# Adaptive layer norm with a sign-weight product: the sum of squares over four partition groups goes from a TensorE product to a DRAM buffer and back

**Profile.** The page is one execution under the profiler, slowest core; times in us unless marked ns, Lnnn a source line. Parts: engine busy times, 40 slices in busy tenths (PEclk is TensorE's granted clock), DMA queues, the critical chain, the costliest instruction groups (busy, mean ns, idle before and its releaser), DMA issues.

```text
span 1212.3 us, 20908 instructions
## 1 busy us (share of the span) xinstructions
PE 1194.9 (99%) x6368; PEld 1025.6 (85%) x6369; DVE 997.3 (82%) x1311; ACT 902.2 (74%) x1802; POOL 186.6 (15%) x136
## 2 busy tenths in 40 slices
PE   6999999999999999999999999999999999999998
PEld 5888888888888888888888888888888888888887
DVE  7888888888888888888888888887888888888886
ACT  6677777777777777777777777777777777777773
POOL 0111111111111111111111111111111111111111
PEclk9999999999999999999999999999999999999999
DMA  7223322332332332233233223323323322332331
GB/s 278 70 105 112 130 104 104 132 110 104 120 122 104 108 134 104 104 127 115 104 117 125 104 104 134 108 104 123 119 104 113 129 104 104 132 110 104 121 122 69
DMA packets 41723, 140.65 MB, mean 116 GB/s; under 512 B 6385, under 2 KB 7410, under 8 KB 41714
## 3 DMA queue, kind: packets, MB, share of 16 engines
q1 hardware_dynamic: 39632, 140.53, 32.4%
q10 hardware_dynamic: 2082, 0.01, 0.1%
HBM read 73.41 MB, written 67.11 MB: 116 GB/s over the span
## 4 chain that ended last, share of the span: by engine, by line
PE 95%; DVE 2%; ACT 1%; issue 1%; DMA 1%; POOL 0%; SPq 0%; DVEq 0%; ACTq 0%
PE big_ps L308 76%; PE h_ps L278 18%; DMA w_rows<-in_L_ffn_weight 1%; DVE signT L433 0%; DVE h L387 0%; PE var_ps L288 0%; ACT hw L230 0%; DVE lo L403 0%; DVE sq_turn L409 0%; ACT hi L222 0%; DVE xs L395 0%; ACT w_sign L243 0%; DVE scaled L498 0%; DVE ys L376 0%; PE big_ps L330 0%
## 5 line engine op out<-in xcount | busy, mean ns | idle before, releaser
L308 PE MATMUL big_ps<-signT,hi 128*128 128x512 f32 x2064 | 651.8, 396 | 2.1 <-DVE signT L433 2.1
L308 PE MATMUL big_ps<-signT,lo 128*128 128x512 f32 x2064 | 638.9, 390 | 0.0
L308 PEld LDWEIGHTS big_ps<-signT,lo 128*128 128x128 f32 x2064 | 387.7, 188 | 84.1
L308 PEld LDWEIGHTS big_ps<-signT,hi 128*128 128x128 f32 x2064 | 378.3, 188 | 74.5 <-DVE signT L433 2.3
L230 ACT ACTIVATE hw<-h,lnw_t 128x128 f32<-128x128 f32 x1024 | 314.2, 390 | 135.6 <-DVE h L387 135.6
L572 POOL TENSOR_TENSOR rstd<-var_eps,neg_half 128x1 f32<-128x1 f32 x128 | 185.5, 1449 | 983.4 <-DVE var_own L425 976.6
L403 DVE TENSOR_TENSOR lo<-hw,hi 128x1024 fp32r<-128x1024 f32 x129 | 158.0, 1225 | 151.3 <-ACT hi L222 151.3
L278 PEld LDWEIGHTS h_ps<-subj_w,xc 128*128 128x128 f32 x2048 | 249.3, 192 | 9.9
L278 PE MATMUL h_ps<-subj_w,xc 128*128 x2048 | 249.9, 275 | 0.0
L207 ACT ACTIVATE x_copy<-xs 128x1024 f32<-128x1024 f32 x128 | 135.3, 1057 | 140.4 <-DMA xs<-in_x 140.4
L387 DVE TENSOR_TENSOR h<-h_ps,bias_dev 128x1024 f32<-128x1024 f32 x128 | 156.5, 1222 | 30.0 <-PE h_ps L278 30.0
(11 more groups left out here) (33 smaller groups left out, 136.3 us busy)
## 6 DMA issues: line engine op xcount, KB each, us to landing
xs<-in_x SPq DMA_DIRECT2D x128, 512.0 KB, 3.7
out<-ys SPq DMA_DIRECT2D x127, 512.0 KB, 2.9
w_rows<-in_L_ffn_weight SPq DMA_DIRECT2D x8, 512.0 KB, 8.0
subj_w<-in_L_cond_weights SPq DMA_DIRECT2D x1, 512.0 KB, 12.7
bias_dev<-in_fside_8xS SPq DMA_DIRECT2D x1, 512.0 KB, 13.5
out_gain<-in_L_ffn_gamma SPq DMA_DIRECT2D x1, 512.0 KB, 8.8
out_shift<-in_L_ffn_beta SPq DMA_DIRECT2D x1, 512.0 KB, 9.6
out<-ys SPq DMA_DIRECT2D x2, 256.0 KB, 2.0
```

The lines of the kernel that those rows point to most:

```text
L308: return nc.tensor.matmul(big_ps[:, par, o:o + HALF], part[:, par, k * P:(k + 1) * P], signT[:, k, o:o + HALF], start=(k == 0 and part is hi),
```

**Old kernel.**

- median time: 1214.64 us
- profiled execution, its own time: 1214.16 us
- its span: 1212.3 us
- granted TensorE clock, mean of the span: 0.999
- PE (TensorE products) busy: 1194.9 us, 99%
- PEld (weight loads) busy: 1025.6 us, 85%
- DVE (VectorE) busy: 997.3 us, 82%
- ACT (ScalarE) busy: 902.2 us, 74%
- POOL (GpSimd) busy: 186.6 us, 15%
- chain that ended last: PE 95% (large products 76%, projection 18%), DVE 2%
- DMA queue of SyncE: 39632 packets, 140.53 MB, 32.4% of 16 engines
- `shift_x` (line 395), `low_part` (line 403) on DVE: 1222 and 1225 ns each
- `sum_chunks` transposing add (line 409): 1238 ns each

**Task.**

```python
w = cond_weights[subjects]; bias = bias[subjects]          # one of 8 subjects
y = einsum('bct,bcd->bdt', x, w) + bias[:, :, None]
mean = mean(y, axis=-1); var = mean((y - mean)**2, axis=-1)
xn = (y - mean) * rsqrt(var + 1e-5) * ln_weight + ln_bias
out = x + einsum('bsk,ok->bso', xn, sign(weight)) * max(abs(weight)) * gamma + beta
```

**Modification.** The add over the four groups leaves TensorE. VectorE now adds the chunks of each partition group down to four numbers per partition (`sq_group`, one per channel group). SyncE's queue writes them to a 2 KB DRAM buffer, waits for that write, and issues four reads that bring each channel's four numbers to the channel's own partition (`sq_own`, whose fifth column holds EPS). `variance` becomes one add over five numbers; the mean's 1/1024 moves into the scale of the square. The two instructions that split the sums for TensorE, the product, its PSUM tile and the making of its 0/1 matrix go.

```diff
+        sq_group = sb("sq_group", [P, NQ])
+        sq_own = sb("sq_own", [P, NQ + 1])
+        var_eps = sb("var_eps", [P, 1])
+        sq_dram = nc.dram_tensor("sq_dram", (NQ, Q, NQ), f32).ap()
...
+            def regroup_squares(b, first=False):
+
+                sp.wait_ge(sq_grouped, b + 1)
+                sp.dma_start(sq_dram.rearrange("g d q -> (g d) q"), sq_group[:]).then_inc(sq_put, 16)
+                if not first:
+                    sp.wait_ge(var_done, b)
+                    sp.sem_inc(own_free, 1)
+                sp.wait_ge(sq_put, 16 * (b + 1))
+                for q in range(NQ):
+                    sp.dma_start(sq_own[q * Q:(q + 1) * Q, 0:NQ], sq_dram[:, :, q].rearrange("g d -> d g"),
+                                 allow_slow_non_contiguous=True).then_inc(sq_got, 16)
...
+            sp.wait_ge(eps_made, 1)
+            regroup_squares(0, first=True)
+            regroup_squares(1)
 
             with sp.Fori(0, B // UNROLL - 1) as g:
                 for u in range(UNROLL):
                     store(UNROLL * g + u, u % 2)
                     load(UNROLL * g + (u + UNROLL), u)
+                    regroup_squares(UNROLL * g + (u + 2))
             for b in range(B - UNROLL, B - 1):
                 store(b, b % 2)
+                if b + 2 < B:
+                    regroup_squares(b + 2)
...
-                nc.scalar.activation(sq[:], h[:, par, :], ACT.Square).then_inc(squared, 1)
+                nc.scalar.activation(sq[:], h[:, par, :], ACT.Square, scale=1.0 / math.sqrt(T))\
+                  .then_inc(squared, 1)
...
-            def sum_squares(b, par, first=False):
-
-                pe.wait_ge(sq_split_done, b + 1)
-                if not first:
-                    pe.wait_ge(var_eps_done, b)
-                nc.tensor.matmul(var_ps[:, par * 2 * T // Q:(par + 1) * 2 * T // Q], fold[:],
-                                 sq_split[:, par, :, :].rearrange("p a n -> p (a n)"),
-                                 start=True, stop=True).then_inc(var_done, 1)
...
-                sum_squares(i, u % 2, first=not steady and i == 0)
...
-            def sum_chunks(b, par, steady):
+            def sum_partitions(b, first=False):
 
                 dve.wait_ge(squared, b + 1)
                 nc.vector.tensor_reduce(sq_turn[:], sq[:].rearrange("p (n d) -> p n d", d=Q),
                                         AX.X, ALU.add, apply_transpose=True).then_inc(sq_turned, 1)
                 dve.wait_ge(sq_turned, b + 1)
-                if steady:
-                    dve.wait_ge(var_done, b - 1)
-                nc.vector.tensor_copy(sq_split[:, par, 0, :], sq_turn[:]).then_inc(sq_high, 1)
-                dve.wait_ge(sq_high, b + 1)
-                nc.vector.tensor_tensor(sq_split[:, par, 1, :], sq_turn[:],
-                                        sq_split[:, par, 0, :].bitcast(f32), ALU.subtract)\
-                  .then_inc(sq_split_done, 1)
-
-            def variance(b, par, steady):
-
-                dve.wait_ge(var_done, b + 1)
-                if steady:
-                    dve.wait_ge(rstd_done, b - 1)
-                nc.vector.scalar_tensor_tensor(var_own[:], var_ps[:, par * 2 * T // Q:(par + 1) * 2 * T // Q],
-                                               T * EPS / (2 * K), own_mean[:], ALU.add, ALU.mult,
-                                               accum_out=var_eps[:, par:par + 1])\
-                  .then_inc(var_eps_done, 1)
+                if not first:
+                    dve.wait_ge(sq_put, 16 * b)
+                nc.vector.tensor_reduce(sq_group[:], sq_turn[:].rearrange("p (k q) -> p q k", k=K),
+                                        AX.X, ALU.add).then_inc(sq_grouped, 1)
+
+            def variance(b, first=False):
+
+                dve.wait_ge(sq_got, 16 * NQ * (b + 1))
+                if not first:
+                    dve.wait_ge(rstd_done, b)
+                nc.vector.tensor_reduce(var_eps[:], sq_own[:], AX.X, ALU.add).then_inc(var_done, 1)
...
-            dve.wait_ge(const_made, 3)
-            nc.vector.tensor_reduce(fold_row[:], ident[:].rearrange("p (q d) -> p d q", d=Q), AX.X, ALU.add)\
-              .then_inc(fold_made, 1)
-            nc.vector.tensor_reduce(own_row[:], ident[:].rearrange("p (q d) -> p q d", d=Q), AX.X, ALU.add)\
-              .then_inc(fold_made, 1)
-            dve.wait_ge(fold_made, 1)
-            nc.vector.tensor_copy(fold[:].rearrange("p (q d) -> p q d", d=Q),
-                                  fold_row[:].rearrange("p (a d) -> p a d", a=1).broadcast_to([P, P // Q, Q]))\
-              .then_inc(fold_made, 1)
-            dve.wait_ge(fold_made, 2)
-            nc.vector.tensor_scalar(own_mean[:].rearrange("p (n q) -> p n q", q=P // Q),
-                                    own_row[:].rearrange("p (a q) -> p a q", a=1)
-                                    .broadcast_to([P, 2 * K, P // Q]), 1.0 / T, None, ALU.mult)\
-              .then_inc(fold_made, 1)
...
-                variance(i, u % 2, steady or i >= 2)
+                variance(i)
                 shift_x(i + 1, u + 1)
                 low_part(i + 1, (u + 1) % 2, True)
-                sum_chunks(i + 1, (u + 1) % 2, True)
+                sum_partitions(i + 1)
...
+            nc.gpsimd.memset(sq_own[:, NQ:], EPS).then_inc(eps_made, 1)
...
-                pool.wait_ge(var_eps_done, b + 1)
+                pool.wait_ge(var_done, b + 1)
                 if steady:
                     pool.wait_ge(big_read, b)
-                nc.gpsimd.tensor_tensor(rstd[:, par:par + 1], var_eps[:, par:par + 1], neg_half[:],
+                nc.gpsimd.tensor_tensor(rstd[:, par:par + 1], var_eps[:], neg_half[:],
                                         ALU.pow).then_inc(rstd_done, 1)
```

More of the change, by code:

```diff
@@ L30 @@
+import math
 from contextlib import ExitStack
@@ L42 @@
 Q = 32
+NQ = P // Q
 EPS = 1e-5
@@ L89, in adaln_ffn @@
         sq = sb("sq", [P, T])
-        var_eps = sb("var_eps", [P, 2])
         rstd = sb("rstd", [P, 2])
@@ L93, in adaln_ffn @@
         ys = sb("ys", [P, 2, T])
[L94 to L97, removed]
         sq_turn = sb("sq_turn", [P, T // Q])
-        sq_split = sb("sq_split", [P, 2, 2, T // Q], f32r)
-        var_own = sb("var_own", [P, 2 * T // Q])
+        sq_group = sb("sq_group", [P, NQ])
+        sq_own = sb("sq_own", [P, NQ + 1])
+        var_eps = sb("var_eps", [P, 1])
+        sq_dram = nc.dram_tensor("sq_dram", (NQ, Q, NQ), f32).ap()
         big_ps = ps("big_ps", [P, 2, T])
         h_ps = ps("h_ps", [P, T])
-        var_ps = ps("var_ps", [P, HALF])
         turn_ps = [big_ps[:, n // 2, (n % 2) * HALF:(n % 2 + 1) * HALF].bitcast(bf16)
@@ L121, in adaln_ffn @@
         const_made = sem("const_made")
-        fold_made = sem("fold_made")
+        eps_made = sem("eps_made")
         signed = sem("signed")
@@ L140, in adaln_ffn @@
         sq_turned = sem("sq_turned")
-        sq_high = sem("sq_high")
-        sq_split_done = sem("sq_split_done")
+        sq_grouped = sem("sq_grouped")
+        sq_put = sem("sq_put")
+        own_free = sem("own_free")
+        sq_got = sem("sq_got")
         var_done = sem("var_done")
-        var_eps_done = sem("var_eps_done")
         rstd_done = sem("rstd_done")
@@ L336, in _ @@
             large_product(-1, 1, False, with_projection_of_0=True)
-            pe.wait_ge(fold_made, 3)
             def window(i, u, steady):
                 project(i + 1, (u + 1) % 2)
-                sum_squares(i, u % 2, first=not steady and i == 0)
                 large_product(i, u % 2, steady or i >= 1)
@@ L352, in _ @@
                     project(i + 1, (u + 1) % 2)
-                sum_squares(i, u % 2)
                 if i + 1 < B:
@@ L485, in _ @@
             low_part(0, 0, False)
-            sum_chunks(0, 0, False)
+            sum_partitions(0, first=True)
             block_max(7)
@@ L503, in _ @@
               .then_inc(shift_step, 1)
-            dve.wait_ge(fold_made, 4)
-            variance(0, 0, False)
+            variance(0, first=True)
             low_part(1, 1, True)
-            sum_chunks(1, 1, False)
+            sum_partitions(1)
             dve.wait_ge(shift_step, 1)
@@ L534, in _ @@
                 add_x(i - 1, u - 1, (i - 1) // 2)
-                variance(i, u % 2, True)
+                variance(i)
                 if i + 1 < B:
```

**Outcome.** The edit saved 1.2% of the run time.

The changed kernel takes 1200.87 us (median of two runs, 1200.54 to 1201.19) against 1214.64 us, a ratio of 0.9883 with a 95% interval of 0.9859 to 0.9907. It is 13.8 us or 1.2% faster. The time lies inside the stated range, near its lower end, but the forecast was 1224 us, a kernel 9 us slower, because the trip through DRAM (from the end of VectorE's group sums to the start of `variance`) would eat up the gain.

A forecast was written before the change was run, and what follows sets the result against it. TensorE, 99% busy, bounds the kernel at 9.19 us a window; a 5.25 us trip plus 4.0 us makes 9.25 us, 7 us more over the run, plus some 2 us for the first window: 1224 us, range 1199 to 1290.

The forecast's parts named there:

- The slot of the product: On TensorE, the leaving product holds it 0.11 us a window, start to next start; 128 windows give back 14 us.
- The loop of VectorE and the transfers: VectorE and DMA in each window: round trip plus 4.0 us, hidden only up to a trip of 5.1 us.
- ordered work: VectorE's work behind the trip, from `variance` through shift, low part and transposing add to the group sum: 4.0 us together.
- The length of the trip: From the end of VectorE's sums through DRAM to `variance`: 4.6 to 5.5 us, taken as 5.25 us.
- signalling: A term of the trip through DRAM, added to the write, the reads and their issues: 0.25 us.
- the sign: Whole run: 1224 us, no real change; chances: faster by over 2% 0.04, within 2% 0.51, slower by over 2% 0.45.
- The prologue: Start of the run: the first window's later variance adds some 2 us.

**Why the prediction was wrong: the trip was mis-sized and stays hidden.**

A window is the work on one sample, 128 of them in a run. The trip is the way of the four group sums through DRAM: from the end of VectorE's sums over the write and the four reads to VectorE's `variance`.

**Main cause.** The kernel is bound by TensorE, and the product that left it took time there. With the product taken out and nothing put in its place the kernel took 1197.7 us, 17.6 us less than the 1215.3 us of the kernel before beside it, and TensorE's window, from one projection's start to the next, was the changed kernel's 9.073 us (9.193 us before). With a product of the same size put back into the changed kernel, reading only the sign matrix and waiting for nobody, the time rose from 1200.9 to 1210.7 us, so 9.8 of the 13.8 us won are shown to be such a product's time on TensorE. Lighter work on VectorE is not the cause: it stayed heavy in the kernel at 1197.7 us and light in the one at 1210.7 us.

**The slot of the product: right.** The prediction took 0.11 us a window from the distance between two starts, 14 us in all. TensorE's window fell by 0.120 us, 15.4 us in all, of which some 1.5 us went on a later start. The distance is 0.112 us in the kernel with the product put back, too, though the window there grew by only 0.094 us, as the first large products behind that product ran 0.018 us faster than with none. The 0.026 us still missing is not two waits and a count in TensorE's queue (with them the kernel took 1211.0 us instead of 1210.7) and not the freshly written sums alone (with another moving operand in the kernel before: 1215.2 us). With signs multiplied by signs in the kernel before, the time fell to 1212.1 us and TensorE's window to the same 9.167 us, so the 0.026 us go with that product's operands or with the read of its output. Which of these stays open.

**The loop of VectorE and the transfers, and its edge: right.** The prediction said that the trip costs nothing as long as trip plus 4.0 us of VectorE's ordered work stays under TensorE's window, the edge being a trip of 5.1 us. With one spare read the mean trip was 5.24 us and the kernel took 1217.6 us; with two it was 5.65 us and the kernel 1269.7 us, with a window of 9.567 us, and TensorE waited 41.7 us instead of 2.1 us at the large products. The ordered work was 3.92 us there, which puts the edge at 9.073 - 3.92 = 5.15 us. So the changed kernel runs with a mean of 4.83 us, only some 0.3 us under the edge.

**The length of the trip: the step that failed.** The prediction gave 4.6 to 5.5 us and took 5.25 us. Its own terms add up to 4.6 to 5.3 us, so 5.25 us is not a middle value but almost the top of them. The trace has 4.83 us on average: 1.65 us for the write (1.1 to 1.8 us was said; 1.4 us in the usual window), 1.31 us from the first read's issue to the last one's (1.35), 1.85 us from the last read's issue to `variance` (1.9, and 0.25 us of signalling on top) and 0.03 us ahead of the write. The signalling had no row behind it, and no run shows it as a term of its own: with the landing it took 1.85 us, 0.3 us less than the two terms together. The sum taken 0.4 us too high is what put the loop at 9.25 us, over TensorE's 9.07 us, as the edge lies in between. It was 23 us of the forecast (0.18 us in 128 windows), and with it the sign. The kernel with one spare read bears that out: its trip was the length that had been taken, and it took 1217.6 us, slower than the kernel before. The 6 us from there to 1224 us are mainly the ordered work, put at 4.0 us and measured at 3.96 us on average there, waits included (0.04 us in 128 windows, 5 us).

The Trainium skill, DMA: Bandwidth & Descriptors, section "Anatomy of one DMA — SWDGE (gpsimd) path", puts the fixed cost of a transfer at about 2.0 us and says of the confirmation of the write that "HBM is heaviest". The trace agrees for the tiny reads, at a median of 2.0 us, and doesn't for the tiny write to DRAM, which usually landed in 1.4 us; these were issued by hardware queues, another path than that section's. An estimate by the Trainium skill's figure, 2.0 us twice and the trace's 1.3 us between the first and the last issue, is 5.3 us, past the edge as my figure was.

**Uneven trips.** In one window of four the write lands late and the trip takes up to 6.2 us, 1.0 us over the edge. Behind the longest one VectorE's window stretches to 10.08 us and the next two shrink to 8.67 us, while TensorE's is 9.07 us in every one of the 110, because TensorE needs the low part only some 2.6 us after VectorE has made it. So the mean counts against the edge, not the longest. The late writes go with the packets of SyncE's queue, counted in the trace, and not with the loop body of four windows: at 1008 packets a window they come every fourth window, with one spare read (1152) alternately after three and four, with two (1296) mostly after three. In the changed kernel the 28 late writes are those issued 1952 to 2960 packets past a multiple of 4096, and none of the 82 others is; with one spare read the stretch is 1888 to 2912 (30 late, one not), with two 1872 to 2944 (28 late). What happens there is not known.

**The prologue: right in kind and in size.** Some 2 us were put down for the first window's later variance. SyncE's first write waited for a fill of EPS that stood behind GpSimd's reduction, and was issued at 35.6 us though its data were there at 32.7 us. The eleventh projection starts at 115.53 us on TensorE, where 115.15 us in the kernel before less nine products of 0.12 us would be 114.07 us: 1.5 us late. With the fill moved to the start the kernel took 1197.8 us, 3.1 us less by the medians and as fast as the kernel that has neither product nor trip (1197.7 us). About 1.2 us of that can be followed in the timelines from the fill to TensorE; 1.0 us had arisen ahead of it, as it does between executions that don't differ there.

**To carry to other kernels.**

When an engine is busy 98% of the span, price what leaves it by the distance between starts, and price the detour not by its length but against the slack of the loop it sits in: its wait plus the ordered work behind it, against the bound engine's window. Where the estimate of that sum straddles the edge, as 4.6 to 5.5 us does 5.1 us, the middle of the estimate doesn't decide; 0.4 us in the sum were 23 us here, and either side deserves its chance. A detour that just fits is brittle: one more read, 0.40 us of trip, cost 17 us, a second one, 0.42 us more, 52 us. And take the bound engine's window from its own starts: an engine that is catching up shows a window that is too short (9.058 us where TensorE's was 9.073 us).

**What the runs showed of the hardware.**

- A 2 KB write from SBUF to DRAM usually landed 1.4 us after its issue (up to 3.1 us), a read of 128 elements of 4 bytes in 1.5 to 2.9 us, median 2.0 us; the issue of such a read holds the queue for 0.43 us, a little longer than that of a 512 KB load or store in the steady windows (0.36 us).
- That write landed late (1.6 to 3.2 us) only when it was issued in one stretch of about 1000 packets out of every 4096 of its queue: in 28 of 110 windows at 1008 packets a window, in 30 at 1152, in 28 at 1296.
- 92,000 more packets (133,884 against 41,723 in all) took the share of the transfer engines on SyncE's queue from 32.4% to 37.6% only, and the load of x from a median of 3.7 to 3.9 us.
- The pace of the large products shortly after a small one depends on that one's surroundings: the first ten take 2.367 us behind signs by signs, 2.385 us with no small product, 2.393 us behind the 0/1 matrix, whether it multiplies the sums or its own columns, with the same large products throughout and a granted clock of 0.997 or more in all of them.
